# Spectral convolution: weight tiles of four frequencies and one staging buffer for the mixed spectrum, stored by ScalarE

**Profile.** How to read it: one execution, slowest core, us unless ns; L and a number is a source line. 1 busy time by engine, 2 the same in 40 slices (tenths; PEclk the granted TensorE clock), 3 DMA queues, 4 the chain that set the end, 5 groups by cost and what they waited for, 6 DMA issues and landing times.

```text
span 2931.3 us, 73915 instructions
## 1 busy us (share of the span) xinstructions
PE 2416.1 (82%) x31616; PEld 2333.1 (80%) x31616; DVE 1599.6 (55%) x2262; ACT 1095.4 (37%) x1122; POOL 305.0 (10%) x1241
## 2 busy tenths in 40 slices
PE   7999999999999917556557556658998898998989
PEld 7999999999999917556457456648997798887978
DVE  5555555555555314544544544446775676766757
ACT  2444444444444404333333333322332232322323
POOL 2323332323332200000000000000000000000000
PEclk9999999999999958777768777769999999999999
DMA  6666776666776799999999999998999999999998
GB/s 198 196 190 195 227 215 199 192 192 194 226 217 196 168 211 266 301 294 329 297 291 317 308 297 312 302 281 315 382 373 341 341 367 352 370 338 340 374 345 304
DMA packets 519827, 817.18 MB, mean 279 GB/s; under 512 B 9184, under 2 KB 271328, under 8 KB 501088
## 3 DMA queue, kind: packets, MB, share of 16 engines
q1 hardware_dynamic: 396128, 748.20, 80.6%
q10 hardware_dynamic: 123360, 63.90, 9.2%
HBM read 541.53 MB, written 270.53 MB: 277 GB/s over the span
## 4 chain that ended last, share of the span: by engine, by line
PE 66%; DMA 15%; SPq 10%; DVE 5%; issue 3%; ACT 0%; POOL 0%; DVEq 0%; ACTq 0%; POOLq 0%
PE ps L947 17%; PE ps L854 16%; PE ps L867 16%; PE ps L959 13%; DMA g_spectrum<-arena 12%; SPq L314 7%; DVE small L595 5%; PE ps L922 3%; DMA wring<-L_conv_weights_imag_dram 1%; PE ps L881 1%; SPq L288 1%; PE ps L883 1%; SPq L332 1%; PE ps L882 1%; DMA f_spectrum<-arena 0%
## 5 line engine op out<-in xcount | busy, mean ns | idle before, releaser
L922 PE MATMUL ps<-arena,wring 128*64 128x64 f32 x8320 | 527.5, 302 | 399.2 <-DVE small L595 208.6
L922 PEld LDWEIGHTS ps<-arena,wring 128*64 128x64 f32 x8320 | 519.9, 221 | 406.8 <-issue 390.5
L947 PE MATMUL ps<-tab,arena 128*64 128x128 f32 x8192 | 520.2, 280 | 88.1 <-issue 59.2
L947 PEld LDWEIGHTS ps<-tab,arena 128*64 128x64 f32 x8192 | 455.3, 140 | 117.7 <-issue 91.7
L833 ACT ACTIVATE arena<-ps,small 128x1024 f16<-128x1024 f32 x256 | 285.0, 1113 | 679.7 <-PE ps L947 679.7
L854 PE MATMUL ps<-tab,wring 128*128 128x128 f32 x4096 | 537.8, 277 | 1.5 <-issue 1.5
L752 ACT ACTIVATE arena<-ps,stat 128x390 f32<-128x390 f32 (+1 forms) x384 | 342.1, 891 | 492.9 <-PE ps L867 492.8
L867 PE MATMUL ps<-tab,arena 128*128 128x130 f32 x4096 | 522.0, 275 | 0.0
L696 DVE SCALAR_TENSOR_TENSOR arena<-ps,small,arena 128x1024 f16<-128x1024 f32 x256 | 328.7, 1284 | 336.8 <-ACT arena L833 336.8
L854 PEld LDWEIGHTS ps<-tab,wring 128*128 128x128 f32 x4096 | 495.2, 193 | 1.7 <-issue 1.7
L867 PEld LDWEIGHTS ps<-tab,arena 128*128 128x128 f32 x4096 | 489.7, 191 | 0.1
(11 more groups left out here) (34 smaller groups left out, 397.5 us busy)
## 6 DMA issues: line engine op xcount, KB each, us to landing
wring<-in_x_dram SPq DMA_DIRECT2D x128, 1024.0 KB, 14.7
out_dram<-wring SPq DMA_DIRECT2D x63, 2048.0 KB, 15.7
wring<-L_conv_weights_real_dram SPq DMA_DIRECT2D x32, 2080.0 KB, 23.8
g_spectrum<-arena SPq DMA_DIRECT2D x64, 1040.0 KB, 20.7
arena<-g_spectrum SPq DMA_DIRECT2D x64, 1040.0 KB, 16.1
f_spectrum<-arena SPq DMA_DIRECT2D x30, 2080.0 KB, 12.8
arena<-f_spectrum SPq DMA_DIRECT2D x15, 4160.0 KB, 34.8
wring<-L_conv_weights_imag_dram ACTq DMA_DIRECT2D x30, 2080.0 KB, 26.2
```

Source lines behind the costliest of these rows:

```text
L922: ins = nc.tensor.matmul(ps_g[(m * GPQ + n) % 4][C * k:C * k + C, y], w_sb[:, m % 2, :, k * KY + n * GK + y], planes[:, s::2 - s, 2 * (m % ...
L947: ins = nc.tensor.matmul(ps_v[n % 2][KH * r:KH * r + KH, b, :, o], g3[:, s, o, n * CB + b, r:r + KH], table.rearrange("p (h m) -> p h m", ...
```

**Timings so far.**

- median of 3 runs: 2934.17 us (2931.5 to 2936.1)
- the profiled execution: its own time, its span: 2933.31 us, 2931.3 us
- TensorE, VectorE, ScalarE, GpSimd busy: 82%, 55%, 37%, 10% of the span
- 0 to 1050 us: TensorE 1008.68 us busy, DMA 199 GB/s
- 1050 to 1080 us: TensorE 0.00 us busy, DMA 201 GB/s
- 1200 to 1400 us: TensorE 115.25, VectorE 86.80, ScalarE 71.53 us busy, DMA 312 GB/s
- 1600 to 1800 us: TensorE 113.22, VectorE 91.25, ScalarE 69.61 us busy, DMA 310 GB/s
- 1950 to 2000 us: TensorE 18.65 us busy, DMA 317 GB/s
- 2000 to 2100 us: TensorE 100.00 us busy, DMA 324 GB/s

**Computes.**

```python
# x (32, 64, 128, 128); weights (4 heads, 64 in, 64 out, 16, 65); all float32
x_freq = rfft2(group_norm(x, G=32), norm='ortho')            # per image and channel
x_seg = x_freq[:, :, :64, :].reshape(B, C, 4, 16, 65)        # 64 row frequencies kept, 65 column frequencies
w = weights_real + 1j * weights_imag
out = einsum('bihxy,hioxy->bohxy', x_seg, w)                 # 64 x 64 channel mixing at every frequency
out_freq = pad(out.reshape(B, 64, 64, 65), rows to 128)
return x + irfft2(out_freq, s=(128, 128), norm='ortho') + bias
```

**Modification.** Weight slots hold four frequencies (`WK = 4`) instead of two, so that a contiguous piece of weights in DRAM has 4 x 65 instead of 2 x 65 numbers; they are loaded once for two pairs, and the first slot in four pieces while the first stage ends. Planes are loaded for one pair at a time into two slots. `g_st` has one buffer instead of two; one transfer of ScalarE stores a pair, on the queue that also loads the imaginary weights, and the copies of a pair wait for the store of the pair before. The turned planes are built in five pieces per pair. The DRAM layout of `g_spectrum` is (frequency, channel, part, image and column) instead of (frequency, part, channel, ...), and the third stage reads it with two transfers where it had one; ring buffers of the first and the third stage lie elsewhere in SBUF.

```diff
+    WK = 4
-    FIRST_PARTS = 5 * 16
+    FIRST_PARTS = 6 * 16
+    W_PIECES = 4
-        g_dram = nc.dram_tensor("g_spectrum", (KX, 2, CO, B * KY), fp32, kind="Internal").ap()
+        g_dram = nc.dram_tensor("g_spectrum", (KX, CO, 2, B * KY), fp32, kind="Internal").ap()
-        wring = ctx.enter_context(nc.sbuf_tensor("wring", [P, 2 * CO * 2 * KY], fp32))
-        arena = ctx.enter_context(nc.sbuf_tensor("arena", [P, 3 * KY * KG * B + 2 * 2 * B * KY], fp32))
+        wring = ctx.enter_context(nc.sbuf_tensor("wring", [P, 2 * CO * WK * KY], fp32))
+        arena = ctx.enter_context(nc.sbuf_tensor("arena", [P, 4 * 2 * KY * B], fp32))
+        planes = arena[:, 0:3 * PLANE // 2].rearrange("p (s k g y b) -> p s k g y b", s=3, k=2, g=BG, y=KY)
+        g_st = arena[:, 3 * PLANE // 2:2 * PLANE].rearrange("p (n y) -> p n y", y=KY)
...
# SyncE
-            def store_g(i, m):
-                copied = (i * BODY2 + m + 1) * G_ACT
-                sp.wait_ge(g_dve, copied)
-                sp.wait_ge(g_act, copied)
...
-                    sp.dma_start(dst, src).then_inc(g_stored[m % 2], 16)
-            for j in range(BODY1 - 4):
+            for j in range(BODY1 - XR):
                 refill(end, j)
-            load_w(0, 0, 0)
...
-            for j in range(BODY1 - 4, BODY1):
+            for j in range(BODY1 - XR, BODY1):
                 refill(end, j)
-            load_w(0, 2, 1)
+                if j % 2:
+                    n = (j - (BODY1 - XR)) // 2
+                    load_w(0, 0, 0, slice(n * CO // W_PIECES, (n + 1) * CO // W_PIECES))
...
-            load_planes(0, 1)
+            load_w(0, WK, 1)
             def mix_turn(i, m, head, x0, last):
-                if not (last and m == BODY2 - 1):
+                if not (last and m > 1):
                     sp.wait_ge(mix_done, (i * BODY2 + m + 1) * GPQ)
-                if not (last and m >= BODY2 - 2):
-                    load_w(head, x0, m % 2, parts=1)
...
+                    load_planes(*((i, m + 2) if m < 2 else (i + 1, m - 2)))
                 if m % 2 and not last:
-                    load_planes(i + 1, m // 2)
-                store_g(i, m)
+                    load_w(head, x0 + m // 2 * WK, m // 2)
# VectorE
             def copy_groups(i, m, first=False):
-                wait(dve, g_stored[m % 2], i * 64 + (m // 2) * 32)
+                wait(dve, g_stored, (i * BODY2 + m) * 16)
...
             def mix_turn(i, m, first=False, last=False):
-                if not last and not (first and m == 0):
-                    build(*((i, m + 1) if m + 1 < BODY2 else (i + 1, 0)))
                 copy_groups(i, m, first)
+                for n in range(GPQ):
+                    if not (last and m == BODY2 - 1):
+                        build(*((i, m + 1) if m + 1 < BODY2 else (i + 1, 0)), n)
+                    if n < WP and not (first and m == 0):
+                        weight_max(i, m, n)
# ScalarE
+            def copy_group(i, m, n):
+                if n == 1:
+                    wait(act, g_stored, (i * BODY2 + m) * 16)
+                act.wait_ge(mix_done, (i * BODY2 + m) * GPQ + n + 1)
+                dst = g_st[:, :, n * GK:n * GK + GK].rearrange("p n y -> p y n")
+                nc.scalar.activation(dst, ps_g[(m * GPQ + n) % 4][:, 0:GK], ACT.Copy).then_inc(g_act, 1)
+            def store_g(i, m):
+                copied = (i * BODY2 + m + 1) * G_ACT
+                act.wait_ge(g_dve, copied)
+                act.wait_ge(g_act, copied)
...
+                dst = g_dram[bass.ds((i * BODY2 + m) * 2, 2)].rearrange("k o r m -> (k o) (r m)")
+                act.dma_start(dst, g_st[:, :, :].rearrange("p n y -> p (n y)")).then_inc(g_stored, 16)
+            def mix_turn(i, m, head, x0, last):
+                for n in range(GPQ):
+                    if n:
+                        copy_group(i, m, n)
+                    if n == GPQ - 1:
+                        store_g(i, m)
+                    if not (last and m == BODY2 - 1):
+                        build(*((i, m + 1) if m + 1 < BODY2 else (i + 1, 0)), n)
+                if m % 2 and not last:
+                    load_imag(head, x0 + m // 2 * WK, m // 2)
# TensorE
+            def mix_pair(i, m):
+                s = m % 2
+                pe.wait_ge(w_loaded[m // 2], (i + 1) * 32 + (0 if m // 2 else 32 * (W_PIECES - 1)))
                 for n in range(GPQ):
+                    pe.wait_ge(pl_dve, (i * BODY2 + m) * GPQ + n + 1)
+                    pe.wait_ge(pl_act, (i * BODY2 + m) * GPQ + n + 1)
                     if n < GPQ - 1:
                         wait(pe, g_act, (i * BODY2 + m - 1) * G_ACT + n + 1)
...
                         pe.wait_ge(g_dve, (i * BODY2 + m + 1) * G_ACT)
                         pe.wait_ge(w_seen, (i * BODY2 + m + 1) * WP)
```

More of the change, by code:

```diff
@@ L106, in spectral_conv_kernel @@
         w_sb = wring[:, :].rearrange("p (s o m) -> p s o m", s=2, o=CO)
[L108 to L116, removed]
         PLANE = KY * KG * B
         XU = CQ * W
[L121 to L126, removed]
+        WT = CO * WK * KY
+        x1 = [wring[:, n * WT // XR:n * WT // XR + XU].rearrange("p (c w) -> p c w", c=CQ) for n in range(XR)]
+        t_sb = wring[:, WT:WT + TR * XU].rearrange("p (s n m) -> p s n m", s=TR, m=P)
+        f_sb = [t.rearrange("p (q m b) -> p q m b", q=KQ, m=NC)
+                for t in (arena[:, PLANE:2 * PLANE], wring[:, 2 * WT - PLANE:2 * WT])]
         stat = ctx.enter_context(nc.sbuf_tensor("stat", [P, 1080], fp32))
@@ L141, in spectral_conv_kernel @@
         consts = cols[18].rearrange("p (n m) -> p n m", n=4)
[L143 to L149, removed]
+        planes = arena[:, 0:3 * PLANE // 2].rearrange("p (s k g y b) -> p s k g y b", s=3, k=2, g=BG, y=KY)
+        first_planes = arena[:, 0:PLANE].rearrange("p (k g m) -> p k g m", k=KG, g=BG)
+        g_st = arena[:, 3 * PLANE // 2:2 * PLANE].rearrange("p (n y) -> p n y", y=KY)
+        g3 = wring[:, WT:2 * WT].rearrange("p (s o b y) -> p s o b y", s=2, o=OQ, b=B)
+        v16 = arena[:, 0:2 * CH * H].bitcast(fp16).rearrange("p (s v b h m) -> p s v b h m", s=2, v=2, b=CB, h=H0)
         x3 = wring[:, 0:XS3 * UB * H0 * W].rearrange("p (s b w) -> p s b w", s=XS3, b=UB)
@@ L200, in spectral_conv_kernel @@
         g_act = sem("g_act")
-        g_stored = [sem(f"g_stored{s}") for s in range(2)]
+        g_stored = sem("g_stored")
         x3_loaded = [sem(f"x3_loaded{s}") for s in range(XS3)]
@@ L237, in pair, with steps_of @@
             return i * (BODY1 // 2) + j // 2
-        def steps_of(e, step):
+        def steps_of(e, step, border=None):
             for j in range(-LEAD, BODY1):
@@ L246, in steps_of @@
             for j in range(BODY1):
+                if border:
+                    border(j)
                 step(NH - 1, j)
@@ L283, in refill, with load_w @@
                     store_group(i, j)
[L285 to L289, removed]
+            def load_w(t_head, x0, slot, o=slice(0, CO)):
+                src = w_real.rearrange("h i o x y -> h i o (x y)")[bass.ds(t_head, 1), :, o, bass.ds(x0 * KY, WK * KY)]
+                sp.dma_start(w_sb[0:C, slot, o], src.rearrange("h i o m -> (h i) o m")).then_inc(w_loaded[slot], 16)
             for j in range(XR):
@@ L309, in load_x3, with load_planes, load_g3 @@
                     sp.dma_start(x3[:, j, b:b + step], rows(x, i, j, b, b + step)).then_inc(x3_loaded[j], 16)
-            def load_planes(q, h):
-                src = f_dram[bass.ds(q, 1), :, :, h * KG:h * KG + KG].rearrange("q r c k g m -> (q r c) (k g m)")
-                sp.dma_start(planes[:, h].rearrange("p k g y b -> p (k g y b)"), src).then_inc(pl_loaded[h], 16)
+            def load_planes(q, m):
+                src = f_dram[bass.ds(q, 1), :, :, 2 * m:2 * m + 2].rearrange("q r c k g m -> (q r c) (k g m)")
+                sp.dma_start(planes[:, m % 2].rearrange("p k g y b -> p (k g y b)"), src).then_inc(pl_loaded[m % 2], 16)
             def load_first(c, g):
[L318 to L321, removed]
-            def store_g(i, m):
-                copied = (i * BODY2 + m + 1) * G_ACT
-                sp.wait_ge(g_dve, copied)
-                sp.wait_ge(g_act, copied)
[L327 to L331, removed]
-                    sp.dma_start(dst, src).then_inc(g_stored[m % 2], 16)
+                src = f_dram[0, 0, c, 0:KG, g].rearrange("c k g m -> c k (g m)")
+                sp.dma_start(first_planes[c, :, g].rearrange("p k g m -> p k (g m)"), src).then_inc(pl_loaded[0], 16)
+            def load_g3(i, s, k=slice(0, KX)):
+                for o in range(OQ):
+                    for r in range(2):
+                        src = g_dram[k, bass.ds(i * OQ + o, 1), r].rearrange("k o m -> k (o m)")
+                        dst = g3[2 * k.start + r:2 * k.stop:2, s, o].rearrange("p b y -> p (b y)")
+                        sp.dma_start(dst, src).then_inc(g3_loaded[s], 16)
             end = NH - 1
-            for j in range(BODY1 - 4):
+            for j in range(BODY1 - XR):
                 refill(end, j)
```

(190 more changed lines are left out.)

1 line of the change is left out of this document (removed).

**Predicted.** The prediction took a loop through the store of the mixed spectrum as the mixing stage's bound. 2934 + 145 (one staging buffer) - 25 (20 at the border, 5 at the end) = 3054 us; predicted 3050 us, range 2950 to 3120.

**Outcome.** New time over old: 1.0802, so slower.

The changed kernel takes 3166.82 us (median of 4 runs, 3164.91 to 3172.82) beside 2932.84 us for the kernel before: ratio 1.0802, 95% interval 1.0782 to 1.0822, slower by 234 us. Its profiled execution has a span of 3171.0 us, 239.7 us above the profile of before.

| stretch | before | after | difference |
|---|---|---|---|
| start to the first mixing matmul | 1094.06 us | 1065.71 us | -28 us |
| first to last mixing matmul | 863.4 us | 1055.3 us | +192 us |
| TensorE idle between mixing and the third stage | 28.9 us | 96.2 us | +67 us |
| third stage | 945.0 us | 953.8 us | +9 us |

A forecast was written before the change was run, and what follows sets the result against it.

The forecast's parts named there:

- The main cause: Mixing stage: with one staging buffer, a pair's copies wait for the store before, one loop per pair, +145 us.
- The forecast of the loop itself: Mixing stage after the change: 19 us plus a landing of 12 or 16 us, 31 and 35 us, mean 33.
- The term: Mixing stage: a pair takes 5 us more than the present about 28 us, over 31 pairs +145 us.
- a loop through the store: Mixing stage before the change: two pairs per turn through the mixed spectrum's store, 57 us, about 28 us a pair.
- the full queue: Mixing stage before: 16.44 us per turn without room in SyncE's queue while planes are issued, which the change takes away.
- the passage to the third stage: End of the mixing stage, TensorE's gap before the third stage: 5 us less.
- The start: Border before mixing: first weights loaded in pieces on two queues cut TensorE's gap by some 20 us.
- The larger weight pieces: Mixing stage: 1040-byte descriptors halve packets and relieve engines; 8.3 MB queued every second pair makes the next landing 16 us.
- The strongest way to the other side: Mixing stage: store lands in 8 us every time, a pair takes 27 us, time 2880 us; faster given 0.14.

**Why the prediction was right in direction and wrong in size.**

The prediction was 3050 us, 116 us slower, with a range to 3120; measured were 3166.82 us, 234 us slower.

**The main cause, foreseen, but priced some 47 us too low in sum.** With one staging buffer for the mixed spectrum, the copies of a pair wait for the store of the pair before, so the store's landing (13.2 to 16.3 us in the steady part) and all that follows it (copy, four weight maxima with builds between, TensorE's last group, ScalarE's last copy, issue) stand in one row, once per pair. That is what made the kernel slower. With weight tiles of two frequencies, a second staging buffer alone brought the time from 3131 to 2987 us and the mixing stage from 1020.0 to 866.9 us, and the kernel before, which has two, took 863.4. With one buffer and the four maxima taken while the store is under way, the kernel took 3027 us, 139 less than the changed kernel. In the changed kernel the stage takes 1055.3 us, 192 more than before; by these runs the lost buffer is 153 of them, and the larger weight tiles, whose transfers delay every second store, are 35. The forecast of the loop itself was good: 31 and 35 us in turn, mean 33; measured 32.6 and 34.6, mean 33.6. The term was mis-sized in the subtraction. It took the pair of before as about 28 us and 31 times a difference of just under 5, +145 us. Measured, the steady difference is 5.6 us (33.6 less 28.0), and the kernel before is faster at its two ends: 863.4 us for 32 pairs are 27.0 a pair, where the changed kernel's 1055.3 are 33.0. So the stage grew by 192 us and not by 145.

**What bounded the kernel before.** The prediction called a loop through the store its bound, and counted in it 16.44 us in which SyncE's queue had no room, which the change would take away. With two staging buffers and tiles of two frequencies, the store goes over ScalarE's queue and nothing waits for it, and yet the stage took 866.9 us, no less than before. Over the stage the share of the DMA engines was 1.05 there and 1.08 before the change, at 310 and 302 GB/s. So the full queue looks like a sign of busy engines and not like time that could be won; that is argued from these shares, and not shown by a run of its own.

**The step that failed: the passage to the third stage.** The prediction took 5 us off it; it costs 67 more. TensorE's gap grew from 28.9 to 96.2 us. The change cuts the first load of the mixed spectrum at 62 of 64 rows, so that all but the last pair can be fetched early, and a transfer of 62 rows is slow: 504 KB in 9.6 to 9.8 us, 52 to 55 GB/s while nothing else runs. Cut at 48 rows instead, the same transfers leave a gap of 24.5 us, and the kernel takes 3099 us, 68 less; the three other kernels tried kept the 62 rows and had gaps of 96.1 to 101.3 us. The prediction's sum has no term for the shape of these loads. The Trainium skill (DMA: Bandwidth & Descriptors, section "Why a DMA increments its semaphore by 16 and not by 1") has the rule: a plain transfer uses the largest number of engines, at most 16, that divides the size of its outer dimension on both sides; for 62 that is 2, for 48, 64 and 16 it is 16. The trace agrees: from 2140 to 2180 us, with only such loads under way, the packets take 12.7% of 16 engines, which is two of them.

**The start.** Loading the first weights in pieces and over two queues was to gain 20 us; the first mixing matmul comes 28 us earlier, and the 26.38 us in which SyncE's queue was occupied with the first weights, in the chain of waits before, are gone from it. That is right in kind and a little larger than forecast; the ring buffers of the first stage moved too, and what each is worth was not tried.

**The larger weight pieces.** The prediction said that they relieve the DMA engines and that the rest of the weights delays every second store. Right: when only weights move, pieces of 1040 bytes ran at 354 GB/s (the changed kernel) and pieces of 520 at 296 (the kernel with tiles of two frequencies and one buffer), yet that latter kernel was 36 us faster than the changed one. In the changed kernel the engines had about 26% of their time free in the mixing stage, so that faster packets won nothing, and a larger tile was a longer queue ahead of the next store.

**The strongest way to the other side** was that the relieved engines land a store in 8 us every time, so that a pair takes 27 us and the kernel 2880. In the steady loop it landed in 13.2 us at best, beside the planes that SyncE issues 2 us earlier.

**The third stage** took 9 us more, which the prediction left out. It reads the mixed spectrum in twice as many transfers of half the size, from another layout, and TensorE's waits for which the profile names no one rose by 12.7 us over 830 us of the stage; whether the transfers or the layout cause it was not tried, and stays open.

**What to carry to other kernels.**

Before a buffer is halved to make room for something else, write out the ring that closes through it: landing time plus everything between landing and the next issue, once per turn instead of once per two turns. If that sum is above the present turn, faster transfers help only as far as they shorten the landing; in this kernel pieces of weights twice as long did not shorten it, and the lost buffer cost 153 us of the mixing stage. When a transfer is cut so that part of it may start early, cut at a count of rows that divides evenly over the DMA engines: 62 and 2 rows instead of 48 and 16 cost 68 us here. No run has two buffers and the cut at 48 rows together; 2987 less these 68 us would be about 2919, an estimate from the two runs, close to the 2928.5 us of the kernel before.

**What was unexpected of the hardware.**

- A load of 62 rows of 8.3 KB moved at 52 to 55 GB/s with nothing beside it, while loads of 48 rows of the same length, beside the last store, kept the engines at least 80% busy and reached 450 GB/s in a slice of 0.85 us.
- A store on a queue waits for what was put on that queue ahead of it: with the maxima taken ahead of the copy, it took 12.1 and 12.2 us to land with nothing ahead of it on its queue, and 27.4 to 27.9 us behind the rest of 4.2 MB of weights. Shortening the loop by 9.0 us therefore gave only 4.1 us a pair. The Trainium skill (DMA: Bandwidth & Descriptors, section "Queues, rings and completion order") says that descriptors are consumed in the order of their ring on each engine; the trace agrees, by these two landing times.
- With two queues moving nothing but weights, pieces of 520 bytes ran at 296 GB/s (9 us of the kernel with tiles of two frequencies and one buffer) and pieces of 1040 bytes at 354 GB/s (16 us of the changed kernel).
